# DLRM tower with a compressed interaction network on one core: another order of bank turns, copies and VectorE slots, and later gathers in the first body

### What is the reference?

```python
# e[b, f] = tbl_f[ids[b, f]]: 512 samples, 39 fields, 16 numbers each -> (512, 39, 16)
def _cin_layer(X0, Xi, W, b):
    H = W.shape[0]                                   # 128
    F0_, Fi = (X0.shape[1], Xi.shape[1])             # 39, then 39 / 128 / 128
    Wr = W.reshape(H, F0_, Fi)
    return jnp.einsum('hjk,bjd,bkd->bhd', Wr, X0, Xi) + b[None, :, None]
X0 = e; Xi = X0; res = []
for W, b in [(W0, b0), (W1, b1), (W2, b2)]:
    Xi = _cin_layer(X0, Xi, W, b)
    res.append(Xi.sum(axis=2))
z = jnp.concatenate(res, axis=1)                     # (512, 384)
h = jnp.concatenate([z, dense_ctx], axis=1)
h = jnp.maximum(h @ W_top1 + b_top1, 0.0)
h = jnp.maximum(h @ W_top2 + b_top2, 0.0)
return h @ W_top3
```

### What was edited?

The empty bank turns N go from behind slot 8 of a tile to behind slot 4. X goes from positions 30 and 31 to 29.6 and 30.6: ScalarE's copy comes before slot 30 in place of behind it. The kinds of a tile's slots become `AVDVVDVDVD` in place of `AVDVVDVVDV`: D at 2, 5, 7 and 9 in place of 2, 5 and 8 (in the last group tiles 1 and 3 keep the former kinds). In the first body GpSimd's ten gathers go from positions 3 to 16.5 to 13 to 34, and its seven pairs from 20 to 33.2 to 35 to 38; the folds stay at 12.5, 22.5 and 32.5 (the fourth is 2.5 slots into the next body). The rest of the diff counts semaphores by the new kinds.

```diff
--- before.py
+++ after.py
@@ -43,8 +43,8 @@
 
 NS = 10
 SG = TG * NS
-KIND = "AVDVVDVVDV"
-NV = NS - KIND.count("D")
+KINDS = ["AVDVVDVDVD"] * TG
+KINDS_LAST = ["AVDVVDVDVD", "AVDVVDVVDV"] * 2
 YB = 7
 
 
@@ -59,11 +59,12 @@
 
 LAG_V = 1.1
 O_ACT = 1.3
-MIDDLE = dict(m=[1.4 + 4.6 * c for c in range(NCH)], x1=(30, 31), o=[21, 30, 40, 50], e=24.5,
-              n=[8.5, 17.5, 26.5, 35.5], g=[3 + 1.5 * i for i in range(QF)], p=[20 + 2.2 * c for c in range(NCH)],
-              q=[], r=[12.5, 22.5, 32.5, 42.5])
-FIRST = dict(MIDDLE, m=[9 + 3.2 * c for c in range(NCH)], q=[0.1 * c for c in range(NCH)])
-LAST = dict(MIDDLE, o=[21, 30, 38, 50])
+MIDDLE = dict(m=[1.4 + 4.6 * c for c in range(NCH)], x1=(29.6, 30.6), o=[21, 30, 40, 50], e=24.5,
+              n=[4.5, 14.5, 24.5, 34.5], g=[3 + 1.5 * i for i in range(QF)], p=[20 + 2.2 * c for c in range(NCH)],
+              q=[], r=[12.5, 22.5, 32.5, 42.5], kinds=KINDS)
+FIRST = dict(MIDDLE, m=[9 + 3.2 * c for c in range(NCH)], q=[0.1 * c for c in range(NCH)],
+             g=[13, 15, 17, 19, 23, 25, 27, 29, 33, 34], p=[35 + 0.5 * c for c in range(NCH)])
+LAST = dict(MIDDLE, o=[21, 30, 38, 50], kinds=KINDS_LAST)
 
 
 def chain_order(at):
@@ -71,7 +72,8 @@
     steps = [(at["x1"][1], ("X", 0, 0))]
     for t in range(TG):
         for k in range(1, NS):
-            steps.append((t * NS + k + (LAG_V if KIND[k] == "V" else 0.2), (KIND[k], t, k)))
+            kind = at["kinds"][t][k]
+            steps.append((t * NS + k + (LAG_V if kind == "V" else 0.2), (kind, t, k)))
     return steps
 
 
@@ -83,7 +85,8 @@
 
 
 def act_order(at):
-    steps = [(t * NS + k, (KIND[k], t, k)) for t in range(TG) for k in range(NS) if KIND[k] != "D"]
+    steps = [(t * NS + k, (at["kinds"][t][k], t, k)) for t in range(TG) for k in range(NS)
+             if at["kinds"][t][k] != "D"]
     steps += [(at["e"] + 0.5, ("E", 0, 0)), (at["x1"][0], ("X", 0, 0))]
     return steps + [(s + O_ACT, ("O", t, 0)) for t, s in enumerate(at["o"])]
 
@@ -162,7 +165,17 @@
     return n if isinstance(body, int) and body == 0 else count(body, CHAINS, n - LATE)
 
 
-SCALED_AT = {(t, k): t * NV + k + 1 - KIND[:k + 1].count("D") for t in range(TG) for k in range(NS)}
+SCALED = TG * NS - sum(kinds.count("D") for kinds in KINDS)
+
+
+def kind_of(g, t, k):
+    return (KINDS_LAST if body_of(g) == "last" else KINDS)[t][k]
+
+
+def scaled(g, t, k):
+
+    kinds = "".join(KINDS_LAST if body_of(g) == "last" else KINDS)[:t * NS + k + 1]
+    return count(g, SCALED, len(kinds) - kinds.count("D"))
 
 
 def count(g, per_group, within):
@@ -424,10 +437,10 @@
                     i -= YB
                 if kind == "L":
                     t, k = divmod(a, NS)
-                    if KIND[k] == "A":
-                        pe.wait_ge(s_scaled, count(of, TG * NV, SCALED_AT[t, k]))
+                    if kind_of(of, t, k) == "A":
+                        pe.wait_ge(s_scaled, scaled(of, t, k))
                     else:
-                        pe.wait_ge(s_chain, chained(of, (KIND[k], t, k)))
+                        pe.wait_ge(s_chain, chained(of, (kind_of(of, t, k), t, k)))
                 elif kind == "E":
                     pe.wait_ge(s_embs, count(of, 1, 2))
                 else:
@@ -574,7 +587,7 @@
                 act.wait_ge(s_unit, count(g, 1, 1))
                 if not (isinstance(g, int) and g < 2):
                     act.wait_ge(s_embd, count(g, 16 * TB, -16 * TB))
-                    act.wait_ge(s_scaled, count(g, TG * NV, -TG * NV))
+                    act.wait_ge(s_scaled, count(g, SCALED, -SCALED))
                     act.wait_ge(s_chain, chained(g - 2, tile_chain(g - 2, TG - 1)[-1]))
                 nc.scalar.copy(embs[:, par, :, :].rearrange("p t f -> p (t f)"),
                                ps[:, 0:TG * NJ]).then_inc(s_embs, 1)
@@ -595,8 +608,8 @@
             def scale(g, par, t, k):
                 ps = bank(g, ("L", t * NS + k, 0))
                 act.wait_ge(s_y, count(g, SG, t * NS + k + 1))
-                to = acc[:, t % 2, :] if KIND[k] == "A" else ps
-                if KIND[k] == "A":
+                to = acc[:, t % 2, :] if kind_of(g, t, k) == "A" else ps
+                if kind_of(g, t, k) == "A":
 
                     of, of_t = (g, t - 2) if t >= 2 else (g - 1, t + 2)
                     if there(of):
@@ -702,7 +715,7 @@
             def add(g, par, t, k, ps):
                 a, n = acc[:, t % 2, :], len(fields_of(k)) * H
                 prev = previous(g, ("V", t, k))
-                dve.wait_ge(s_scaled, count(g, TG * NV, SCALED_AT[t, k]))
+                dve.wait_ge(s_scaled, scaled(g, t, k))
                 if prev is not None:
                     after(g, prev)
                 nc.vector.tensor_tensor(a[:, 0:n], ps[:, 0:n], a[:, 0:n], ALU.add).then_inc(s_chain, 1)
```

### Where does the old version spend its time?

One profiled execution on the slowest core, in us unless ns is written; L12 is line 12 of the kernel. 1 busy time (PEld: TensorE's weight loads), 2 busy tenths in 40 slices (PEclk: granted clock), 3 DMA queues, 4 the chain that ended last, 5 costly groups with the idle time before them and its releaser, 6 DMA issues.

```text
span 687.7 us, 11824 instructions
## 1 busy us (share of the span) xinstructions
PE 640.1 (93%) x2492; PEld 454.0 (66%) x2492; DVE 529.6 (77%) x1233; ACT 524.9 (76%) x1881; POOL 403.1 (59%) x490
## 2 busy tenths in 40 slices
PE   0396999999999999999999999999999999998998
PEld 0154677777777777777777777777777777765563
DVE  2654788888888978888888888888888788886641
ACT  0364888788888888898888888888888888996641
POOL 6787667585848484858576676858482621112320
PEclk9998999999999999999999999999999999999999
DMA  6555131314040403131221314130404000600000
GB/s 219 129 132 130 39 95 13 121 13 122 8 125 6 126 5 105 26 83 50 50 83 29 103 13 120 13 119 9 123 8 125 2 5 0 234 1 0 1 1 0
DMA packets 66835, 44.53 MB, mean 65 GB/s; under 512 B 47457, under 2 KB 50401, under 8 KB 66546
## 3 DMA queue, kind: packets, MB, share of 16 engines
q1 hardware_dynamic: 61682, 42.85, 21.3%
q0 software_dynamic: 5120, 1.32, 2.7%
HBM read 40.89 MB, written 1.94 MB: 62 GB/s over the span
## 4 chain that ended last, share of the span: by engine, by line
PE 60%; issue 18%; DVE 8%; POOL 8%; ACT 4%; DMA 1%; SPq 1%; DVEq 0%; POOLq 0%; ACTq 0%
PE y L469 13%; PE y L470 12%; PE y L471 12%; PE ps_x L456 12%; DVE acc L708 4%; DVE acc L699 4%; POOL xb L665 2%; PE y L477 2%; PE y L539 2%; POOL halves L784 2%; POOL rows L770 2%; ACT y L606 1%; ACT acc L606 1%; PE y L520 1%; POOL fold L788 1%
## 5 line engine op out<-in xcount | busy, mean ns | idle before, releaser
L606 ACT ACTIVATE y<-y,embs 128x128 f32<-128x128 f32 x1472 | 398.7, 387 | 60.5 <-PE y L471 58.4
L708 DVE TENSOR_TENSOR acc<-y,acc 128x512 f32<-128x512 f32 (+1 forms) x384 | 256.2, 669 | 78.7 <-ACT y L606 61.9
L469 PE MATMUL y<-w_hi,x_hi 128*128 128x512 f32 (+1 forms) x640 | 299.9, 469 | 7.9 <-DVE acc L699 6.5
L470 PE MATMUL y<-w_lo,x_hi 128*128 128x512 f32 (+1 forms) x640 | 247.8, 387 | 0.0
L471 PE MATMUL y<-w_hi,x_lo 128*128 128x512 f32 (+1 forms) x640 | 246.8, 386 | 0.0
L699 DVE SCALAR_TENSOR_TENSOR acc<-y,embs,acc 128x128 f32<-128x128 f32 x768 | 216.4, 344 | 14.2 <-PE y L471 2.6
L770 POOL DMA_INDIRECT rows<-in_table,idx x160 | 153.2, 958 | 55.9 <-issue 42.4
L469 PEld LDWEIGHTS y<-w_hi,x_hi 128*128 128x128 f32 x640 | 120.4, 188 | 70.3 <-issue 17.9
L470 PEld LDWEIGHTS y<-w_lo,x_hi 128*128 128x128 f32 x640 | 120.8, 189 | 41.8 <-issue 21.9
L784 POOL TENSOR_TENSOR halves<-acc 128x256 f32<-128x256 f32 x64 | 47.0, 734 | 169.5 <-DVE acc L708 169.1
L456 PE MATMUL ps_x<-xb,w0s 117*128 117x512 f32 x224 | 116.9, 608 | 28.9 <-DVE xb L665 28.9
(11 more groups left out here) (57 smaller groups left out, 207.5 us busy)
## 6 DMA issues: line engine op xcount, KB each, us to landing
xb<-xt SPq DMA_DIRECT2D x112, 234.0 KB
xa<-xt SPq DMA_DIRECT2D x16, 234.0 KB
rows<-in_table,idx POOLq DMA_INDIRECT x160, 2.4
outer<-in_w SPq DMA_DIRECT2D x1, 2496.0 KB, 11.7
xb<-in_w SPq DMA_DIRECT2D x1, 2496.0 KB, 9.6
embd<-embs SPq DMA_DIRECT2D x128, 10.0 KB, 1.8
xt<-rows SPq DMA_DIRECT2D x80, 20.0 KB, 1.6
emb_t<-xt SPq DMA_DIRECT2D x16, 78.0 KB
```

Of the source, the lines that this page charges most:

```text
L469: nc.tensor.matmul(o[:, 0:n], hi, w_hi[:, c], start=True, stop=False)
L470: nc.tensor.matmul(o[:, 0:n], hi, w_lo[:, c], start=False, stop=False)
L606: last = nc.scalar.mul(to[:, c], ps[:, c], embs[:, par, t, f:f + 1])
L708: nc.vector.tensor_tensor(a[:, 0:n], ps[:, 0:n], a[:, 0:n], ALU.add).then_inc(s_chain, 1)
```

### How long did it take before?

| | before |
|---|---|
| time, median of 3 runs (lowest to highest) | 694.28 us (692.86 to 694.95) |
| time of the profiled execution, and its span | 689.61 us, 687.7 us |
| TensorE matmul busy | 640.1 us (93%) |
| VectorE busy | 529.6 us (77%) |
| ScalarE busy | 524.9 us (76%) |
| GpSimd busy | 403.1 us (59%) |
| TensorE idle before L456, waiting for VectorE's L665 | 28.9 us, once (the start) |
| TensorE idle before L477, "issue" | 6.3 us, once |
| TensorE idle before L469, waiting for VectorE's L699 | 6.5 us, 17 times, longest 0.4 us |
| GpSimd in the first body: pairs L665, then 7 gathers L770, then the fold L784 of tile 0 | from 44.53, from 54.23, from 62.71 us |
| GpSimd: fold L784 of the first body's tile 1, 2, 3 | from 70.63, 77.55, 87.58 us |
| X's copy L586 on ScalarE: first and last of 16 | from 37.5 and 589.3 us |

### What happened to the run time?

New time over old: 0.9703, so faster.

The changed kernel takes 673.27 us (median of 4 runs, 673.03 to 673.45), the kernel before beside it 693.82 (692.86 to 694.95): a ratio of 0.9703, interval 0.9686 to 0.972, 20.6 us less. The profiled execution after took 673.45 us, that of before 689.61, which was the shortest of its runs; so the two traces account for 16.1 us (the two spans, 687.7 and 671.6).

The account below looks back on a forecast made before the run. The prediction took TensorE to bound the kernel from the first body on, so that its idle time counts. From 694.3 us it took 4 for the first body and 4.5 for the middle bodies: 686 us, range 678 to 693.

Parts of the forecast that it names:

- 4 us less from the first body: First body: TensorE's wait before the first outer product shrinks about 3.7 us, plus some 0.5 us of slow clock; summed as -4.
- 4.5 us less from the middle bodies: Middle bodies: new kinds, X's earlier copy and D slots freeing banks without ScalarE save 0.3 us per body, about -4.5.
- the gathers hold the first body: First body: GpSimd, still gathering, folds tile 0 only from 62.71; gathers behind the folds let it fold at 59.1.
- a slow clock: First outer product: takes 1.41 us at a lower clock where a later one takes 0.54; some 0.5 us to gain.
- the moved pairs would just fit: First body's fourth fold: gathers and pairs end near 87 us, the outer product needing it comes near 90; fits narrowly.
- a body has some 1.2 us to win: Middle bodies: a body takes 36.6 us, TensorE's work about 35.4; at most 1.2 us each, some 17 over the kernel.
- a quarter of it would be won: Middle bodies: of the at most 1.2 us a body, 0.3 us is expected, about -4.5 in all.
- the prediction's sum for its work: Middle bodies: TensorE's own work is about 35.4 us a body, from passes of 0.23, M of 0.86, O of 0.54.
- X's earlier copy takes away VectorE's wait of 0.56 us: Middle bodies: X's earlier copy can remove VectorE's 0.56 us wait, set against the work the new kinds give it.
- the new kinds cost VectorE and relieve ScalarE: Middle bodies: ScalarE loses 3.4 us a body, VectorE gains some 1.1 us and works near 32 of 36 us.
- The way to lose that was named: Middle bodies: VectorE, most loaded, gets behind after X and holds banks; 0.6 us more per body gives 699; slower: 0.13.

### Why was the prediction wrong?

The forecast was 686 us, in a range of 678 to 693: 4 us less from the first body and 4.5 us less from the middle bodies, at 0.3 us each. The way was right, and both terms of the sum were too small.

The main cause of the measured outcome is two waits of TensorE for a PSUM bank at the end of every middle body, 0.27 us before the outer product and 0.64 us before the next body's first slot. The change removes both: from X's copy in one body to that in the next (the period) it takes 35.60 us in place of 36.52, and the bodies behind the first one take 12.6 us less in the traces. The second part is the first body, 8.8 us less, in which GpSimd gathered rows while TensorE waited for a fold. A start and an end that are 5.3 us longer together leave the 16.1 us by which the two traces differ.

- **That the gathers hold the first body was right; its size was wrong, by a misread row.** The prediction took the add that ended at 59.11 us for tile 0's last one, so that the fold could start no earlier than that, and counted 4 us, 0.5 of them for a slow clock. VectorE's and ScalarE's timeline of the kernel before shows which add it was:

```profile
50.03 1.16 DVE L708 TENSOR_TENSOR acc<-y,acc 128x384 f32<-128x384 f32 x2
...
58.54 0.56 DVE L708 TENSOR_TENSOR acc<-y,acc 128x384 f32<-128x384 f32 x1
...
63.54 1.14 ACT L606 ACTIVATE acc<-y,embs 128x128 f32<-128x128 f32 x4 [5.69 <-POOL halves L784]
```

  Each tile ends with an add of 384 columns. Tile 0's is the second of the pair from 50.03 and ends at 51.19; the one that ends at 59.10 is tile 1's. GpSimd ended its pairs at 53.25 and could have folded there; it gathered for 9.5 us instead. By then ScalarE stood as well, for 5.69 us, since tile 2 writes the half of `acc` that tile 0 had used. With the gathers behind, the outer product starts with no wait at 58.83, and the first body, from the transposes ahead of it to its own, takes 23.6 us for 32.4. Of the 8.8 us, 6.3 are the idle time before the outer product, and 1.6 lie between it and the body's transposes: 5.18 us at a mean granted clock of 0.70 before, 3.59 at 1.00 after, where the prediction had 0.5. With the gathers alone moved in the kernel before the first body takes 24.4 us; with them alone put back in the changed kernel, 31.8 us, and 680.84 us in all for 673.27. The rest of the 8.8, some 0.9, goes with the empty turns: with these alone put back in the changed kernel the first body takes 24.8 us.
- **That the moved pairs would just fit was wrong, by 0.83 us.** The sum had them end near 87 us and the fourth outer product come near 90, with no wait. All comes earlier, and the outer product more so: VectorE has added up tile 3 at 79.87, the pairs end at 83.17 and the fold starts behind them, and the outer product, which could have followed the pass that ended at 84.26, waits until 85.08. It ends 1.06 us later than it would have without the wait. The body in which this falls takes 37.57 us, as before the change; with the gathers and pairs put back it takes 36.48.
- **That a body has some 1.2 us to win was too high; that a quarter of it would be won was wrong, and is the main failure.** The period went from 36.52 to 35.60 us, and that is all there was: TensorE then works 40.00 of 40 us (the prediction's sum for its work was 35.4). The step that failed was to price the middle bodies by how busy ScalarE and VectorE are, where the question was which bank TensorE waits for, and whose reader frees it last. The prediction did not price the moved empty turns at all. Their place counts: the four turns stood behind slots 8, 17, 26 and 35 of the body's 40 (not all behind slot 8 of a tile, as the text on the change has it) and now stand behind 4, 14, 24 and 34. The one behind slot 35 left the next body's slot 0 the bank of slot 35, a D slot, whose reader VectorE ended 0.24 us after the outer product had ended (339.83 and 339.59). With it behind slot 34, slot 0 gets a bank that has been free for a round, and slot 1, one slot later, gets that of slot 35. With the four turns alone put back the period is 35.88 us and the kernel takes 678.33.
- **That X's earlier copy takes away VectorE's wait of 0.56 us was right**, and it was worth more than as idle time of VectorE: it brings forward what VectorE releases up to the end of the body, the bank for the outer product among it. With the copies alone put back the period is 35.92 us, the outer product is 0.26 us late again, and the kernel takes 677.13. With turns and copies both put back the period is 36.51, the former one, and the kernel takes 684.03 us.
- **That the new kinds cost VectorE and relieve ScalarE was right and hardly mattered.** VectorE is at 36.19 of 40 us and TensorE waits for no bank in a middle body; with the former kinds put back the kernel takes 674.12 us, at a period of 35.63.
- **The way to lose that was named, VectorE falling behind after X, did not come**: no wait for VectorE shows in the middle bodies of the trace after. With the new kinds and X's copies back at their late place the period is 35.92 us, still under the former 36.52.

The Trainium skill, page "Perfetto Trace Analysis", section "Optimization Strategy", says that a gap which repeats on the engine that should be saturated can mean that there is too little buffer for the next tile. The trace agrees as to what was waited for: 0.27 and 0.64 us in every middle body, for a bank. It needed no more banks, though: there are 7 before and after, and only the order of their turns changed.

### What carries over to other kernels?

When a saturated engine loses a little in every round of a loop, find the two or three instructions that come late, and ask of each which buffer it waits for and who frees that last; busy shares of the other engines don't answer that, and an engine at 90% of the time may still hold nobody up, as VectorE at 36.19 of 40 us here. A rotation of buffers need not be even: count back one round from the instruction that comes late, and if it lands on the buffer of the slowest reader, put an empty turn there instead. Work that delays that reader can be moved ahead of it as far as its inputs allow. In a prologue, put what later rounds need (here gathers for three groups ahead) behind what the present round waits for, look at what the moved work holds up in its new place, and check which tile a row belongs to before using its time.

### What did the runs show of the hardware that was not expected?

The end of the kernel took 3.9 us longer in the trace after than in that before, and most of it goes with TensorE's clock. After its wait for the last fold (2.45 us idle after the change, 1.67 before) TensorE goes on with the top layers; busy time by window from there on, of the kernel after and of the kernel before (the granted clock is the third column from the end):

```profile
core 0: us, PE busy (x) PEld busy (x) DVE busy (x) ACT busy (x) POOL busy (x), PEclk, DMA share, GB/s
...
614.40:628.50 14.10, 13.95 (x23) 5.75 (x24) 6.64 (x8) 5.91 (x13) 3.48 (x5) 0.64 0.01 2
```

```profile
core 0: us, PE busy (x) PEld busy (x) DVE busy (x) ACT busy (x) POOL busy (x), PEclk, DMA share, GB/s
...
634.00:645.00 11.00, 10.85 (x24) 5.03 (x25) 6.65 (x8) 5.91 (x13) 3.48 (x5) 0.84 0.01 1
```

The clock fell to its level of 1.2 GHz for part of the stretch, 0.64 of full speed on the mean after and 0.84 before. It fell at work, not in the wait: before, it stood at 1.00 from 634.1 to 637.6 and at 0.51 in the next 3.5 us; after, at 1.00 from 614.5 to 615.3 and at 0.52 in the next 5.1. From that outer product to the first pass that follows the stretch TensorE took 13.08 us after (614.55 to 627.63) and 9.73 before (634.15 to 643.88): 3.35 of the 3.9 us that the end is longer in the trace after. The length of the wait does not decide it. With X's copies put back TensorE also waited 2.45 us there, and two of the first three products of the top layers took 1.12 and 1.02 us, as before the change (1.12, 1.02 and 1.01); with the bank turns put back it waited 1.67 us, and they took 1.73, 1.91 and 1.91, nearly as in the changed kernel (1.90, 1.91 and 1.91).

Runs of one and the same kernel differ alike: the kernel with the later gathers alone took 682.65 and 683.04 us in runs with a mean granted clock of 0.997, and 685.86 and 686.17 with 0.993. The kernel before took 689.73 to 690.52 in the three runs beside it with 0.993 to 0.995, and 693.37 to 694.25 in the four with 0.988. Only one run of each kernel has a trace, so it is not shown that these 3 to 4 us lie at the end. They would explain why the profiled execution of the kernel before, at 0.993, is 4.2 us under its median in the first set. The clocks of that set's other runs of it were not recorded, so this stays open; but where the clocks are known and nearly alike (0.993 before, 0.992 after) the change is worth 16 us, and the rest of the 20.6 may be the clock's.
